# Moving the feed-forward steps to other units of an attention loop: plain units where a new quad begins

## The chip, the cores and the metric

The kernel runs on one core of a Trainium2 chip. The metric is the device time of one execution in microseconds (us); several executions of each kernel are compared, and each also has one profiled execution, from which all rows below come. TensorE does the matrix products (PE in the rows), VectorE and ScalarE the elementwise work (DVE, ACT), GpSimd a few sums (POOL), and SyncE issues transfers (SP). Every engine works through its own list of instructions in order, and engines wait for each other on semaphores only.

## The reference

A transformer layer with modulation, on two batches of 1024 tokens with 256 features:

```python
h = layernorm(x) * (1 + ca) + sa
x = x + ga * attention(h)            # 16 query heads, 8 key heads, head size 16, softmax over 1024 keys
h = layernorm(x) * (1 + cb) + sb
gu = h @ ternary(w_gate_up).T        # 256 -> 2 x 1024
hid = silu(gate) * up
x = x + gb * (rms_norm(hid) @ ternary(w_proj).T)
```

The scale and shift vectors come from a small product with the condition; the two feed-forward weights are rounded to three levels per group of 64.

## The kernel before, in words

The tokens are cut into four blocks of 512. After a preparation (weights transposed, queries and keys projected for all blocks), TensorE, ScalarE and VectorE each run a function `turn(i, ffn)` once per block (L1068, L726, L1644). A turn has 32 units: four groups of four heads (quads) times eight tiles of 128 keys. In unit u TensorE makes the scores of that tile in two halves (`scores(i, u, 0)` and `scores(i, u, 1)`, L932), ScalarE takes the exponential of each half (L735), and TensorE weighs the values with the result two units later (`weigh(i, u - LAG)`, L957). The sums of one quad gather in one bank, `pv`, over eight units. Then VectorE takes the quad out of the bank (`take_quad`, L1559): a transposition out of `pv`, which sets `pv_copied`, then a reciprocal, a product and, for every second quad, one more transposition. The first `weigh` of the next quad, in units 10, 18 and 26 (and in unit 2 of the next block), overwrites the bank and so waits for `pv_copied` (L966). `take_quad` stands in VectorE's units 9, 17 and 25 (`AT_ATTN`).

During block i the feed-forward part of block i - 1 is done in between, by tables of units. Units 2 to 8 do the output projection, the second layer norm and the modulation: `modulate2` (L1584) in VectorE's units 7 and 8 writes the operand `h2`. Sixteen feed-forward steps follow, in the units of `AT_FFN` (L380). Step s is, on TensorE, `gate_up(s)` (L999, eight products into `gu_ps`) and `project(s - 1)` (L1013, four products into `pj_ps`); on ScalarE a tanh after the two exponentials of the unit (L739); on VectorE `ffn_step` (L1598): two operations that make `hid` (L1605, L1608) and two that split it in a high and a low part (L1312, L1313); on GpSimd the squares. `gate_up(s)` waits until `hid` of step s - 1 is made, since that frees `gu_ps`; `project(s - 1)` waits for the split. Steps 0 to 7 belong to the first half of the tokens, 8 to 15 to the second. `project(8)` overwrites `pj_ps` and waits for `pj_free`, which VectorE sets in `leave_pj` (L1615), placed by `AT_LEAVE`. `sum_squares` (L1027) stands in the units `AT_RMS`, the pieces of `finish` (L1622) in `AT_FINISH`.

A unit on TensorE is normally: first half of the scores, weigh, second half of the scores, then the step. In a unit of `AT_TOGETHER` both halves of the scores come ahead of the weigh. In a unit of `AT_NEW_QUAD` (10, 18, 26) the order is its own: first half of the scores, `gate_up`, second half, `project`, and the weigh last (L1072 to L1079).

Ahead of the turns every engine reads a flag that VectorE computes (L1389) and branches on it (L1250); `keep_warm` (L784) makes products of no use into a bank, at the start and in the last block.

Of the kernel before, what the change touches and what calls it, by code (L numbers as in the profile page):

```python
# [37 lines left out]
P = 128  # L38
# [46 lines left out]
def adaln_layer(nc, x, wq, wk, wv, wo, w_gate_up, w_proj, cond, wmod, out):  # L85
# [26 lines left out]
    with ExitStack() as ctx:  # L112
# [7 lines left out]
        ident = sb("ident", [P, P])  # L120
# [56 lines left out]
        wide = sb("wide", [HEADS, 1])  # L177
# [57 lines left out]
        pv_ps = ctx.enter_context(nc.psum_tensor("pv", [P, BQ], F32))  # L235
# [141 lines left out]
        FIRST_GROUPS, LAST_GROUPS = slice(0, 1024 // GROUP), slice(1024 // GROUP, 2048 // GROUP)  # L377
        AT_SCALES = (None, 5, 12)
        AT_W = (24, 26, 28, 29, 30, 31)
        AT_FFN = (10, 11, 12, 13, 14, 15, 16, 18, 19, 21, 22, 23, 24, 26, 27, 28)  # L380
        AT_NEW_QUAD = (10, 18, 26)
        AT_TOGETHER = (3, 8, 11, 12, 13, 14, 15, 16, 19, 22, 23, 24, 27, 28)
        AT_LEAVE = 20
        AT_RMS = (22, 30)
        AT_FINISH = (26, 27, 28)
        AT_LAST_PJ = 30
        REST_WEIGHTS, REST_LN2, REST_H2 = 14, 21, 4
        MOD_ATTN, MOD_REST = (0, 1), (2, 5, 3, 4)
        LAG = 2
# [391 lines left out]
        @block.tensor  # L781
        def _(pe):
            mm, turn_in = nc.tensor.matmul, nc.tensor.transpose
            def keep_warm(products):  # L784


                for _ in range(products):
                    mm(pv_ps[:, 0:P], ident[:], ident[:], start=True, stop=True)  # L788

            pe.wait_ge(ident_made, 1)  # L790
            keep_warm(REST_WEIGHTS)
# [36 lines left out]
            def turn_wo(b):  # L828

                pe.wait_ge(wo_scaled, (b + 1) * KC * KC)  # L830
                bank = (v_ps, xt_ps[:, 1, :])[b]
                for c in range(KC):
                    for o in range(KC):
                        ins = turn_in(bank[:, (2 * c + o) * P:(2 * c + o + 1) * P], wo_gated[:, b, o, c * P:(c + 1) * P],
                                      ident[:])
                ins.then_inc(wo_turned, 1)
# [69 lines left out]
            turn_in(qn_ps[0:1, 0:HEADS], wide[:], ident[0:HEADS, 0:HEADS]).then_inc(flag_turned, 1)  # L906
            pe.wait_ge(h_made, KC * BLOCKS)
            turn_wo(1)

            def value_tile(n, t):  # L910

# [87 lines left out]
            def gate_up(i, s):  # L999
                half, hc = s // HC, s % HC  # L1000
                n = (i - 1) * STEPS + s
                pe.wait_ge(h2_made, i * KC)
                if s:
                    pe.wait_ge(hid_made, n)
                for gu in range(2):
                    for c in range(KC):
                        for part in range(HALVES):
                            ins = mm(gu_ps[:, gu, :], w_gu_t[:, c, gu * H + hc * P:gu * H + (hc + 1) * P],  # L1008
                                     h2[:, c, part, half * HALF:(half + 1) * HALF],
                                     start=(c == 0 and part == 0), stop=(c == KC - 1 and part == HALVES - 1))  # L1010
                ins.then_inc(gu_made, 1)
# [56 lines left out]
            def turn(i, ffn, wide):  # L1068

                for u in range(UNITS):  # L1070
                    scores(i, u, 0, wide)
                    if ffn and u in AT_NEW_QUAD:  # L1072
                        s = AT_FFN.index(u)
                        gate_up(i, s)
                        scores(i, u, 1, wide)
                        if s:
                            project(i, s - 1)
                        weigh(i, u - LAG)
                        continue  # L1079
                    together = ffn and u in AT_TOGETHER  # L1080
                    if together:
                        scores(i, u, 1, wide)
                    if u >= LAG:
                        weigh(i, u - LAG)
                    if u < LAG and ffn:
                        weigh(i - 1, UNITS + u - LAG)
                    if not together:
                        scores(i, u, 1, wide)
                    if ffn and u in AT_FFN:
                        s = AT_FFN.index(u)  # L1090
                        gate_up(i, s)
                        project(i, s - 1)
                    if ffn:
                        if u in AT_WO:
                            project_attn(i, AT_WO.index(u))
                        if u in AT_H2:
                            turn_normed2(i, AT_H2.index(u))
                        if u == AT_LAST_PJ:
                            project(i, STEPS - 1)
                        if u in AT_RMS:  # L1100
                            sum_squares(i, AT_RMS.index(u))
                    elif u == AT_GATE:
                        spread_gate()
                    elif any(u in at for at in AT_VALUES):
                        n = [u in at for at in AT_VALUES].index(True)
                        value_tile(n, AT_VALUES[n].index(u))
                    elif u == AT_TOP:
                        turn_top()
                    elif u == AT_BOUNDS:
                        spread_bounds()  # L1110
                    elif u in AT_W:
                        turn_weights(AT_W.index(u))
# [148 lines left out]
        def _(dve):  # L1261
# [381 lines left out]

            def turn(i, ffn):  # L1644
                for u in range(UNITS):
                    if u in AT_ATTN and u < AT_FFN[0]:
                        take_quad(i, AT_ATTN.index(u))
                    if ffn:
                        if u == AT_ATTN3:
                            take_quad(i - 1, QUADS - 1)  # L1650
                        if u in AT_WO:
                            add_attn(i, AT_WO.index(u))
                        if u == AT_LN2:
                            ln_scale(range(QT))
                            ln_rows(range(QT), lambda t: x1[:, t, :], lambda t: normed[:, t, :], normed2_made)
                            dve.wait_ge(normed2_made, i)
                        if u in AT_H2:
                            modulate2(i, AT_H2.index(u))
                    if ffn and u == AT_LEAVE:
                        leave_pj(i, 0)  # L1660
                    if ffn and u in AT_FFN:
                        ffn_step(i, AT_FFN.index(u))
                    if u in AT_ATTN and u >= AT_FFN[0]:
                        take_quad(i, AT_ATTN.index(u))
                    if ffn:
                        if u in AT_FINISH:
                            finish(i, 0, AT_FINISH.index(u))
                        if u == AT_RMS[1]:
                            leave_pj(i, 1)
                        if u == UNITS - 1 and i < BLOCKS - 1:  # L1670
                            for stage in range(3):
                                finish(i, 1, stage)
                    if ffn:
                        continue
                    for r, units in enumerate(AT_QUANTISE):
                        if u == AT_SCALES[r]:
                            scales(r)
                        for op, at in enumerate(units):
                            if u == at:
                                quantise(r, op)  # L1680
                    if u in AT_VALUES_COPY:
                        copy_values(AT_VALUES_COPY.index(u))
                    if u == AT_GATE_COPY:
                        dve.wait_ge(misc_made, FIRST_GATE + 1)
                        v.tensor_copy(ffn_gate[:].rearrange("p b n -> p (b n)"), misc_ps[:]).then_inc(misc_free, 1)
                    if u == AT_W[0] - 1:
                        bound_weights()
                    if u == AT_TOP:
                        top_weights()
                    if u == AT_BOUNDS:  # L1690
                        copy_bounds()
                    if u == AT_MAKE:
                        make_scales()
                    if u in AT_W:
                        n = AT_W.index(u)
                        dve.wait_ge(misc_made, FIRST_W[n] + 1)
                        src = misc_ps[:].bitcast(BF16)
                        if n < 4:
                            ins = v.tensor_copy(w_gu_t[:, :, n * 4 * P:(n + 1) * 4 * P],
                                                src.rearrange("p (c o) -> p c o", c=KC))  # L1700
                        else:
                            ins = v.tensor_copy(w_pr_t[:, 4 * (n - 4):4 * (n - 3), :].rearrange("p c n -> p (c n)"), src)
                        ins.then_inc(misc_free, 1)
# [92 lines left out]
```

## Time and profile before

| | us |
|---|---|
| median of 3 runs | 413.2 |
| lowest and highest run | 408.64 and 414.71 |
| profiled execution | 407.64 |
| its span, first to last instruction | 405.8 |
| PE busy in the span | 384.9 (95%) |
| ACT busy | 306.8 (76%) |
| DVE busy | 289.0 (71%) |
| POOL busy | 88.2 (22%) |
| one block's turn, e.g. from the first `gate_up` at 136.27 to the next at 218.60 | 82.33 |

The profiled execution lies 5.56 below the median of the runs. Between the span and its time lie 1.84 us. The busy shares are means over stages with different limits; what bounds a stage is read from the rows of that stage. In timelines a row is: start in us, duration in us, engine, line, operation, output and inputs by tile name, how many were merged; at the end, if there is one, the idle time just before and who ended it. Areas are reused, so a tile can carry the name of another (`w_pos` and `w_neg` hold the feed-forward values, `w_stage` holds `h2`).

### The profile page before, as it was taken

What the parts mean: (1) busy time and instruction counts of PE and PEld (TensorE: products, weight loads), DVE (VectorE), ACT (ScalarE), POOL (GpSimd) and SP (SyncE); (2) the same over time, 40 slices, a digit from 0 to 9 for tenths busy, and PEclk for the clock granted to TensorE, in tenths of its full rate; (3) what the DMA queues carried; (4) which work ended last, traced back from release to release, by engine and by line L of the source; (5) the groups of instructions that cost most, each with busy time, mean ns of one, the idle gap of its engine ahead of it and who ended that gap; (6) DMA issues with size and microseconds to landing.
All of it is one profiled execution on the core that took longest, in us unless ns stands there. A gap on an engine that the chain in (4) does not pass through costs nothing.

```text
span 405.8 us, 7335 instructions
## 1 busy us (share of the span) xinstructions
PE 384.9 (95%) x2746; PEld 168.3 (41%) x2746; DVE 289.0 (71%) x687; ACT 306.8 (76%) x377; POOL 88.2 (22%) x128
## 2 busy tenths in 40 slices
PE   7999899999999999999999999999999999999993
PEld 7663433222333344443323444433334434347462
DVE  4979899968545767668566676676657656768995
ACT  2446499999888888888889788789698887841660
POOL 3044000000000043344100442432004425320330
PEclk9999999999999999999999999999999999999998
DMA  7944990000000202020300000002000000000001
GB/s 247 358 160 140 284 256 29 0 21 22 0 21 0 60 1 61 2 59 2 111 0 22 0 22 0 21 2 72 2 0 2 0 2 2 2 26 2 26 3 55
DMA packets 17799, 21.23 MB, mean 52 GB/s; under 512 B 2016, under 2 KB 15072, under 8 KB 17760
## 3 DMA queue, kind: packets, MB, share of 16 engines
q1 hardware_dynamic: 16480, 18.62, 15.3%
q0 software_dynamic: 480, 1.57, 1.1%
q10 hardware_dynamic: 800, 0.53, 0.4%
q8 instruction: 24, 0.39, 0.4%
q14 instruction: 15, 0.12, 0.1%
HBM read 13.90 MB, written 6.82 MB: 51 GB/s over the span
## 4 chain that ended last, share of the span: by engine, by line
PE 76%; ACT 10%; DVE 8%; issue 4%; DMA 2%; SPq 0%; DVEq 0%; ACTq 0%
PE pv L968 25%; PE scores L953 13%; PE ffn L1008 12%; ACT probs L735 9%; PE ffn L1022 6%; PE scores L867 4%; PE scores L1164 2%; PE pv L867 2%; DMA w_gu_t<-in_L_attn_wv_dram 2%; PE misc L985 1%; PE ffn L985 1%; PE misc L916 1%; PE ffn L895 1%; PE ffn L953 1%; PE scores L825 1%
## 5 line engine op out<-in xcount | busy, mean ns | idle before, releaser
L735 ACT ACTIVATE probs<-scores 128x1024 f32<-128x1024 f32 x235 | 229.1, 1033 | 35.1 <-PE scores L953 34.6
L968 PE MATMUL pv<-probs,v_all 128*32 128x512 f32 x1024 | 136.4, 604 | 1.1 <-DVE pv_squares L1564 0.8
L953 PE MATMUL scores<-q_wide_op,k_wide_op 48*128 48x512 f16 x470 | 81.5, 384 | 5.8 <-ACT probs L735 3.5
L953 PEld LDWEIGHTS scores<-q_wide_op,k_wide_op 48*128 48x128 f16 x470 | 19.7, 93 | 91.2 <-ACT probs L735 61.0
L1605 DVE SCALAR_TENSOR_TENSOR w_neg<-w_pos,ffn 128x256 f32<-128x256 f32 x48 | 20.2, 421 | 45.8 <-ACT w_pos L739 45.6
L1008 PE MATMUL ffn<-w_stage,w_gu_t 128*128 128x256 f16 x384 | 50.2, 274 | 1.4 <-DVE w_stage L1313 0.8
L1008 PEld LDWEIGHTS ffn<-w_stage,w_gu_t 128*128 128x128 bf16 x384 | 33.7, 98 | 38.0 <-issue 33.0
L632 POOL TENSOR_TENSOR w_neg<-w_pos 128x256 f32<-128x256 f32 x42 | 27.4, 653 | 85.1 <-DVE w_pos L1608 85.1
L629 POOL TENSOR_TENSOR w_neg<-w_pos 128x256 f32<-128x256 f32 x6 | 4.0, 668 | 157.9 <-DVE w_pos L1608 105.2
L968 PEld LDWEIGHTS pv<-probs,v_all 128*32 128x32 f32 x1024 | 20.3, 107 | 39.7 <-issue 33.3
L1313 DVE TENSOR_TENSOR w_neg<-w_pos,w_neg 128x256 f16<-128x256 f32 x48 | 34.4, 716 | 1.6
L633 POOL TENSOR_TENSOR w_neg<-w_neg 128x256 f32<-128x256 f32 x42 | 33.1, 787 | 3.3
L1022 PE MATMUL ffn<-w_pr_t,w_neg 128*128 128x256 bf16 x192 | 29.0, 274 | 0.0
L739 ACT ACTIVATE w_pos<-ffn,tanh_scale 128x256 f32<-128x256 f32 x48 | 22.9, 476 | 7.6 <-PE ffn L1008 7.6
L1608 DVE SCALAR_TENSOR_TENSOR w_pos<-w_neg,hid_scale,ffn 128x256 f32<-128x256 f32 x48 | 23.1, 481 | 1.7
L735 ACT ACTIVATE probs<-ffn 128x1024 f32<-128x1024 f32 x21 | 22.5, 1070 | 0.6 <-PE ffn L953 0.5
L1564 DVE STREAM_TRANSPOSE pv_squares<-pv 128x512 f32<-128x512 f32 x16 | 11.4, 712 | 13.1 <-PE pv L968 13.0
L1022 PEld LDWEIGHTS ffn<-w_pr_t,w_neg 128*128 128x128 f16 x192 | 16.9, 98 | 6.2 <-issue 2.0
L1164 PE MATMUL scores<-w_stage,w_gu_t 128*128 128x512 f16 x64 | 15.2, 380 | 1.0 <-DVE probs L1746 0.9
L1312 DVE CAST w_neg<-w_pos 128x256 f16<-128x256 f32 x48 | 14.1, 293 | 1.7
L788 PE MATMUL pv<-ident 128*128 128x128 f32 x78 | 11.8, 322 | 1.6 <-POOL ident L572 1.6
L707 ACT ACTIVATE probs<-scores 128x512 f16<-128x512 f32 x8 | 4.8, 597 | 10.0 <-PE scores L867 10.0
(234 smaller groups left out, 435.6 us busy)
## 6 DMA issues: line engine op xcount, KB each, us to landing
q_wide_op<-q_scratch SPq DMA_DIRECT2D x32, 96.0 KB, 2.3
k_wide_op<-k_scratch SPq DMA_DIRECT2D x16, 192.0 KB, 3.6
x_sb<-_attn_hidden_states_dram SPq DMA_DIRECT2D x4, 512.0 KB, 8.5
w_stage<-in_L_ffn_w_gate_up_dram SPq DMA_DIRECT2D x2, 1024.0 KB, 13.3
q_scratch<-probs SPq DMA_DIRECT2D x8, 256.0 KB, 3.3
out_dram<-w_stage POOLq DMA_DIRECT2D x6, 256.0 KB, 2.7
w_bf<-in_L_wmod_dram SPq DMA_DIRECT2D x1, 1024.0 KB, 9.1
q_scratch<-probs SPq DMA_DIRECT2D x8, 128.0 KB, 3.4
```

Source lines behind the costliest of these rows:

```text
L632: steps.then(nc.gpsimd.tensor_tensor(hid_sq, hid[:, s % 2, :], hid[:, s % 2, :], ALU.mult))
L633: nc.gpsimd.tensor_tensor(sq_sum[:, half, :], sq_sum[:, half, :], hid_sq, ALU.add).then_inc(hid_squared, 1)
L735: nc.scalar.activation(probs[:, u % RING, p], scores_bank(i, u, p)[:], ACT.Exp).then_inc(probs_made, 1)
L739: nc.scalar.activation(tanh_g[:, s % 2, :], gu_ps[:, 0, :], ACT.Tanh, scale=tanh_scale[:]).then_inc(tanh_made, 1)
L867: ins = mm(dst, lhs, h_bufs[i][:, c, :], start=(c == 0), stop=(c == KC - 1))
L953: ins = mm(scores_bank(i, u, p)[:, e, :], k_op[rows, 2 * g + p, kt * P:(kt + 1) * P], q_op[rows, i % 2, 2 * g + p, :], start=True, stop=True)
L968: ins = mm(pv_ps[32 * h:32 * h + 32, :], v_all[:, i // 2, g, kt, h // 2, :], probs[:, u % RING, h // 2, h % 2, :], start=(kt == 0), stop=( ...
L1008: ins = mm(gu_ps[:, gu, :], w_gu_t[:, c, gu * H + hc * P:gu * H + (hc + 1) * P], h2[:, c, part, half * HALF:(half + 1) * HALF], start=(c = ...
L1022: ins = mm(pj_ps[:, t, :], hid_parts[:, s % 2, part, t * P:(t + 1) * P], w_pr_t[:, hc, :], start=(hc == 0 and part == 0 and t == 0), stop= ...
L1164: ins = mm(scores_ps[s % 2][:, gu, :], w_gu_t[:, c, gu * H + s * P:gu * H + (s + 1) * P], h2[:, c, part, :], start=((c, part) == first), s ...
L1313: v.tensor_tensor(parts[1], src, parts[0], ALU.subtract).then_inc(signal, 1)
L1608: v.scalar_tensor_tensor(hid[:, k, :], silu_g, hid_scale[:], gu_ps[:, 1, :], ALU.mult, ALU.mult).then_inc(hid_made, 1)
```

## The change

`AT_FFN` becomes 11 to 17, 19 to 25, 27 and 28 (sixteen units as before). Units 10, 18 and 26 have no step any more, and units 17, 20 and 25 have one. The order of its own in `AT_NEW_QUAD` is gone: these units now run as plain ones. `AT_TOGETHER` is the steps' units without the first one after each plain unit (11, 19, 27). `AT_LEAVE` goes from 20 to 21 and the first of `AT_RMS` from 22 to 23, one unit later each; on VectorE `take_quad` now always stands ahead of the unit's other work, so in units 17 and 25 ahead of a step. Ahead of the flag five products of `keep_warm` are added, into the scores' bank that the preparation has just left.

```diff
-        AT_FFN = (10, 11, 12, 13, 14, 15, 16, 18, 19, 21, 22, 23, 24, 26, 27, 28)
-        AT_NEW_QUAD = (10, 18, 26)
-        AT_TOGETHER = (3, 8, 11, 12, 13, 14, 15, 16, 19, 22, 23, 24, 27, 28)
-        AT_LEAVE = 20
-        AT_RMS = (22, 30)
+        AT_FFN = (11, 12, 13, 14, 15, 16, 17, 19, 20, 21, 22, 23, 24, 25, 27, 28)
+        AT_TOGETHER = (3, 8, 12, 13, 14, 15, 16, 17, 20, 21, 22, 23, 24, 25, 28)
+        AT_LEAVE = 21
+        AT_RMS = (23, 30)
...
+        REST_FLAG = 5
...
-            def keep_warm(products):
+            def keep_warm(products, bank=pv_ps[:, 0:P]):
...
-                    mm(pv_ps[:, 0:P], ident[:], ident[:], start=True, stop=True)
+                    mm(bank, ident[:], ident[:], start=True, stop=True)
...
             turn_wo(1)
+            keep_warm(REST_FLAG, xt_ps[:, 0, 0:P])
...
                     scores(i, u, 0, wide)
-                    if ffn and u in AT_NEW_QUAD:
-                        s = AT_FFN.index(u)
-                        gate_up(i, s)
-                        scores(i, u, 1, wide)
-                        if s:
-                            project(i, s - 1)
-                        weigh(i, u - LAG)
-                        continue
                     together = ffn and u in AT_TOGETHER
...
                         gate_up(i, s)
-                        project(i, s - 1)
+                        if s:
+                            project(i, s - 1)
...
-                    if u in AT_ATTN and u < AT_FFN[0]:
+                    if u in AT_ATTN:
                         take_quad(i, AT_ATTN.index(u))
...
                         ffn_step(i, AT_FFN.index(u))
-                    if u in AT_ATTN and u >= AT_FFN[0]:
-                        take_quad(i, AT_ATTN.index(u))
```

## Rows read from the trace of the kernel before

**Rows 1.** The page: busy time by engine, and the chain that ended last, by engine.

```profile
PE 384.9 (95%) x2746; PEld 168.3 (41%) x2746; DVE 289.0 (71%) x687; ACT 306.8 (76%) x377; POOL 88.2 (22%) x128
PE 76%; ACT 10%; DVE 8%; issue 4%; DMA 2%; SPq 0%; DVEq 0%; ACTq 0%
```

**Rows 2.** Busy time by stretch: window, length, engines' busy, granted clock (PEclk), DMA.

```profile
48.00:52.00 4.00, 2.57 (x21) 1.58 (x19) 1.96 (x10) 2.08 (x6) 0.00 (x0) 1.00 0.99 313
130.00:190.00 60.00, 59.33 (x472) 24.76 (x464) 40.28 (x88) 50.41 (x62) 20.10 (x28) 1.00 0.12 31
```

**Rows 3.** Timeline of PE, full unit 13 of block 1, up to unit 14's scores.

```profile
144.73 0.61 PE L953 MATMUL scores<-q_wide_op,k_wide_op 48*128 48x512 f16 x4
...
146.27 1.05 PE L1008 MATMUL ffn<-w_stage,w_gu_t 128*128 128x256 f16 x8
147.15 0.60 PE L1022 MATMUL ffn<-w_pr_t,w_neg 128*128 128x256 bf16 x4
147.68 0.61 PE L953 MATMUL scores<-q_wide_op,k_wide_op 48*128 48x512 f16 x4
```

**Rows 4.** Timeline of ACT beside Rows 3: tanh of unit 13, exponentials of 14.

```profile
147.35 0.47 ACT L739 ACTIVATE w_pos<-ffn,tanh_scale 128x256 f32<-128x256 f32 x1 [0.19 <-PE ffn L1008]
148.18 1.94 ACT L735 ACTIVATE probs<-scores 128x1024 f32<-128x1024 f32 x2 [0.35 <-PE scores L953]
```

**Rows 5.** Timeline of DVE beside Rows 3: the step of unit 13.

```profile
147.86 0.42 DVE L1605 SCALAR_TENSOR_TENSOR w_neg<-w_pos,ffn 128x256 f32<-128x256 f32 x1 [0.94 <-ACT w_pos L739]
148.32 0.48 DVE L1608 SCALAR_TENSOR_TENSOR w_pos<-w_neg,hid_scale,ffn 128x256 f32<-128x256 f32 x1
...
149.16 0.71 DVE L1313 TENSOR_TENSOR w_neg<-w_pos,w_neg 128x256 f16<-128x256 f32 x1
```

**Rows 6.** Timeline of PE, end of unit 9 and start of unit 10, block 1.

```profile
135.35 0.65 PE L953 MATMUL scores<-q_wide_op,k_wide_op 48*128 48x512 f16 x4
136.27 1.05 PE L1008 MATMUL ffn<-w_stage,w_gu_t 128*128 128x256 f16 x8 [0.27 <-DVE w_stage L1313]
```

**Rows 7.** Timeline of DVE there: quad 0 leaves the bank.

```profile
136.25 0.72 DVE L1564 STREAM_TRANSPOSE pv_squares<-pv 128x512 f32<-128x512 f32 x1
```

**Rows 8.** Timeline of ACT there: exponentials of units 9 and 10.

```profile
135.78 2.92 ACT L735 ACTIVATE probs<-scores 128x1024 f32<-128x1024 f32 x3 [0.23 <-PE scores L953]
```

**Rows 9.** Timeline, unit 2 of block 2: a quad leaves, the next one's weigh.

```profile
198.41 0.72 DVE L1564 STREAM_TRANSPOSE pv_squares<-pv 128x512 f32<-128x512 f32 x1 [1.59 <-PE pv L968]
...
199.27 1.07 PE L968 MATMUL pv<-probs,v_all 128*32 128x512 f32 x8 [0.17 <-DVE pv_squares L1564]
```

**Rows 10.** Timeline of PE: starts of units 17, 19, 20, 22 and 23.

```profile
156.53 0.39 PE L953 MATMUL scores<-q_wide_op,k_wide_op 48*128 48x512 f16 x2
...
161.27 0.60 PE L953 MATMUL scores<-q_wide_op,k_wide_op 48*128 48x512 f16 x4
...
164.22 0.39 PE L953 MATMUL scores<-q_wide_op,k_wide_op 48*128 48x512 f16 x2
...
168.84 0.61 PE L953 MATMUL scores<-q_wide_op,k_wide_op 48*128 48x512 f16 x4
...
172.23 0.60 PE L953 MATMUL scores<-q_wide_op,k_wide_op 48*128 48x512 f16 x4
```

**Rows 11.** Timeline of DVE, unit 20: the first half leaves `pj_ps`.

```profile
166.33 0.68 DVE L1618 TENSOR_TENSOR w_stage<-ffn,ffn_gate 128x512 f32<-128x512 f32 x1
```

**Rows 12.** Timeline of PE: starts of units 28 and 29, block 1.

```profile
185.81 0.61 PE L953 MATMUL scores<-q_wide_op,k_wide_op 48*128 48x512 f16 x4
...
189.04 0.39 PE L953 MATMUL scores<-q_wide_op,k_wide_op 48*128 48x512 f16 x2
```

**Rows 13.** Timeline: PE ahead of and after the flag; warming products of the last block.

```profile
48.68 0.66 PE L834 MATMUL scores<-ident,attn 128*128 128x128 f32 x4
...
50.76 0.39 PE L953 MATMUL scores<-q_wide_op,k_wide_op 48*128 48x512 f16 x2 [1.43 <-DVE probs L1373]
...
365.93 4.85 PE L788 MATMUL pv<-ident 128*128 128x128 f32 x42
```

## The prediction, made before the changed kernel was run

> **What bounds the kernel now.** I read the page first, then the busy time by stretch, then one unit in the timeline, engine by engine. TensorE is busy in 95% of the span and carries 76% of the chain that ended last [rows 1]; while the feed-forward steps of block 1 run, it is busy for 59.33 of 60 us, at the full granted clock, 1.00 [rows 2]. One full unit shows why. Its scores and weigh take 1.54 (144.73 to 146.27), `gate_up` 0.88, `project` 0.53, then the next unit starts, 2.95 after the first [rows 3]. ScalarE needs 1.94 and 0.47 of that and idles 0.35 and 0.19 [rows 4]. VectorE begins the step 1.59 after the start of `gate_up`, has `hid` ready at 148.80, 2.53 after that start, and the split at 149.87, 3.60 after it [rows 5]. So the loop from `gate_up` over the tanh and `hid` to the next `gate_up` is shorter than the unit, by some 0.4, and TensorE's own work sets the pace. Little idle time is left to be won; what the change adds in waits shows in full.
>
> **What stays.** TensorE has the same 16 steps, 64 halves of scores and 32 weighs in a block. No transfer is moved: SP's loads hang on counts of scores and are wanted a block later, POOL's stores hang on the last piece of `finish`, which keeps its units. Only order and waits change, so I follow TensorE through block 1 from the point where the two orders part, and compare the start of unit 29, 189.04 before [rows 12].
>
> **Units 10 to 12.** Before, TensorE stood free at 136.00, waited 0.27 for `h2`, and ran `gate_up(0)` ahead of the weigh [rows 6]. After, the first weigh of quad 1 comes straight after the scores, and it needs the bank that VectorE empties from 136.25 to 136.97; VectorE had no idle time before that, it came from `modulate2` [rows 7]. From the end of such a transposition to the weigh it took 0.14 (199.13 to 199.27) [rows 9]. So the weigh starts at 137.11 and TensorE idles 1.11. Behind the weigh in its queue stand the second half of unit 10's scores and all of unit 11. ScalarE cannot use the time: its three exponentials end at 138.70 before only because the second scores of unit 10 came at 137.25 [rows 8]; now they come at 138.11. Then 0.57 for two halves, 1.00 for the weigh, 0.32, and `gate_up(0)` at 140.00, ending after 0.98 at 140.98. With exponentials 0.94 apart, the last of unit 11 ends near 141.5 and holds the second scores of unit 12 for 0.3; the tanh follows, `hid` is ready near 142.9, `gate_up(1)` starts at 143.04, 0.2 late, and unit 13 at about 144.5.
>
> **Units 13 to 19.** Five full units of 2.95 [rows 3] reach 159.25. In unit 17 `take_quad` now stands ahead of `ffn_step(6)`. Step 5's split ends 0.65 into `gate_up(6)`; the transposition is through at 1.37 and the weigh may start at 1.51, while TensorE reaches it at about 1.7, so the wait of the new quad is hidden here. The step behind it is late by about 1.3, and the plain unit 18 covers that, as no step follows for 4.6; without that cover the 1.3 would stand on the path. Units 18 and 19 are a plain unit and one with separate scores, as 20 and 21 were: 168.84 - 164.22 = 4.62. The old pair 17 and 18 took 161.27 - 156.53 = 4.74 [rows 10], so 0.12 is won here, and again at 26. Unit 20 starts at 163.87.
>
> **Units 20 and 21.** After a unit with separate scores the tanh stands behind a late exponential; by the same steps `hid` is 0.07 late and its split 0.1, so unit 20 takes 3.12 and ends at 166.99. Then comes the term that I had to work out: `leave_pj`. Before, it ran in a unit without a step, done at 167.01, well ahead of unit 22 at 168.84 [rows 10, 11]. Now it stands on VectorE behind `ffn_step(8)`: 3.60 after `gate_up(8)` [rows 3, 5] plus 0.68 [rows 11] and two hand-overs of some 0.06 is 4.40. `project(8)`, which waits for it, is due at 3.05 + 0.88 = 3.93. TensorE idles 0.47; queued behind are all scores of unit 22, and so ScalarE. Bounds: nothing if VectorE gets to it between steps, 0.7 if it comes whole; I take 0.47, since VectorE's queue is in order. Unit 22 starts at 170.41.
>
> **Units 22 to 28.** One unit of 2.95, one of 3.39 with the sum of squares (172.23 - 168.84, [rows 10]), two of 2.95, a pair of 4.62, one of 3.12: 170.41 + 19.98 = 190.39. Unit 28 took 3.23 before [rows 12], partly behind a piece of `finish` that now has the step-free unit 26. Against 189.04 that is 1.35 later in each of three blocks, 4.1. Bounds: 0.5 per block if the wait at unit 10 alone remains, 1.95 if half of the 1.3 in unit 17 also shows; 1.6 to 5.9.
>
> **The flag.** 21 warming products took 4.85, so five take 1.16 [rows 13]. TensorE idles 1.43 there, from 49.34 to 50.76 [rows 13], in which it waits for the flag and branches. The products end at 50.50 if the branch goes on beside them, and push it back by up to 1.16 if it starts after them. Between 0 and 1.16 I take 0.3, nearer the hidden end. What the idle does to the clock: nothing in this execution, 1.00 over the stretch in which TensorE is busy for 2.57 of 4 us [rows 2].
>
> The Trainium skill, page "TensorE: Matmul & The Clock Gate", section "A second HAM failure mode: psum-queue depth-cycling", says that many short idles between groups of matmuls can make the clock swing between its levels; here the row of the flag speaks against it. By the row the new waits cost only themselves; by that rule they would also cost clock, the last rival below.
>
> **Sum.** 4.1 + 0.3 = 4.4. Against the profiled execution, 405.8 of span and 1.84 around it, that gives 412.0. It lies 5.56 below the median of the runs, 413.2, and no row shows what the other executions spend there. I therefore put the sum on the mean of the four executions, (407.64 + 408.64 + 413.2 + 414.71) / 4 = 411.05: 415.4. With the bounds, 1.6 to 7.0, on 407.64 and 413.2 the ends are 409.2 and 420.2.
>
> **Rivals.**
> *The waits are absorbed.* ScalarE or VectorE turns out to have the slack to hide the waits at units 10 and 21, and only the gains stay: twice 0.12 and up to 0.2 at unit 28, 0.4 per block. For: before, the same bank changes without a row of its own in unit 2 cost 0.17 [rows 9]. Against: there VectorE was idle 1.59 before it, at unit 10 it is not [rows 7]. 411.05 - 1.2 = 409.9.
> *The clock at the flag.* In some executions the idle of 1.43 lets the clock fall, which would explain runs 1 to 7 above the profiled one, and the five products fill it. Then every execution is like the lowest run: 408.64 + 4.4 = 413.0. For: the spread. Against: the clock in the rows is 1.00 [rows 2]. The section "HAM oscillation — how this bites in real kernels" of the same page of the Trainium skill says that long enough idle re-throttles TensorE; no run here shows it.
> *Slower: the clock falls at unit 10.* TensorE idles 1.11 and then waits on ScalarE and VectorE; if the granted clock drops to the lower of its levels there, TensorE's work up to unit 13 (about 7 us) takes up to twice as long: up to 7 more per block. It decides from 1.3 per block on, as 4.4 and 3.9 make 2%. With 4 per block: 415.4 + 12 = 427. Against: the 1.43 at the flag with no fall [rows 2, 13].
>
> **Chances.** Forecast 0.58, absorbed 0.15, clock at the flag 0.22, clock at unit 10 0.05. The forecast's own range is 412 to 420; with the two rivals below it the range is 409 to 420. A difference under 2%, 8.3 us, is about what this measurement can tell from none. Faster by more than that (under 404.9) needs absorbed waits and the clock at once: 0.04. Slower (over 421.5) is the last rival and the tail of the forecast: 0.08. Within: 0.88.
>
> **What would show it.** In the changed trace: an idle of about 1.1 ahead of the weigh of unit 10 with the transposition as releaser, three times; one of about 0.5 ahead of `project(8)`; no wait for the bank in units 18 and 26; a block of about 83.7 in place of 82.33. Wrong, if the block is 82.3 or less, if VectorE reaches quad 0 before 136.25, if the first scores come clearly after 51.1, or if the clock falls below 1.00 inside a block.

## The result, and the profile after

The changed kernel takes 412.28 us (median of 20 runs, 409.96 to 413.34); the kernel before, run beside it, 408.75 (20 runs, 407.01 to 414.77). The ratio is 1.0066 [1.0042, 1.0091], some 2.7 us, so it is slower by less than 2%. The ratio leaves disturbed runs out, and gives less than the medians of all, which lie 3.53 apart; the lowest runs lie 2.95 apart. Of the three runs that the forecast had, two, 413.2 and 414.71, lie where the experiments below show executions with a lower mean granted clock of TensorE.

The forecast was 415.4, in the range 409 to 420. That the change would cost time, and less than 2%, came true. Two of its numbers did not: the base on which the sum was put, and the size of the sum.

The page of the changed kernel, busy time by engine and the chain that ended last, is to be laid beside [rows 1]:

```profile
PE 388.3 (95%) x2756; PEld 170.5 (42%) x2756; DVE 289.1 (70%) x687; ACT 306.5 (75%) x377; POOL 88.3 (21%) x128
PE 72%; ACT 11%; DVE 9%; issue 4%; DMA 2%; SPq 0%; DVEq 0%; ACTq 0%
```

TensorE has ten entries more and still 95% of its span, yet its share of the chain fell from 76% to 72%: more of the path now runs over waits for ScalarE and VectorE. How much that is, the chain shows best at places that both kernels pass alike: the first output projection of blocks 1, 2 and 3 and the projection after the last block (start us, us, what). First the kernel before:

```profile
118.41 1.92 PE misc L985 x8
200.67 1.99 PE misc L985 x8
283.00 1.99 PE misc L985 x8
364.10 1.15 PE scores L1127 x4
```

and the changed kernel:

```profile
119.57 1.92 PE misc L986 x8
202.78 1.99 PE misc L986 x8
286.06 1.99 PE misc L986 x8
368.11 1.15 PE scores L1121 x4
```

From the first row to the last it is 245.69 before and 248.54 after: 2.85 more in three blocks, 0.95 each (82.26, 82.33 and 81.10 became 83.21, 83.28 and 82.05). This difference is the measure in the experiments below; over kernels whose blocks are the same code it repeats within 0.02, where executions of one kernel spread by several us. The rest of the span's 4.8 (410.6 against 405.8) lies outside the blocks: 1.16 ahead of the first row, and 0.79 behind the last. The windows (window, length, busy PE, PEld, DVE, ACT and POOL, granted clock, DMA share, GB/s) show what happened there, first in the kernel before:

```profile
10.00:20.00 10.00, 9.41 (x50) 6.36 (x51) 9.14 (x37) 5.08 (x9) 0.00 (x0) 1.00 1.08 359
```

then in the changed one:

```profile
10.00:20.00 10.00, 9.57 (x46) 6.07 (x46) 9.18 (x36) 4.62 (x9) 0.00 (x0) 0.83 1.08 359
48.00:52.00 4.00, 3.68 (x33) 3.29 (x33) 2.39 (x10) 1.35 (x5) 0.00 (x0) 1.00 0.86 296
130.00:190.00 60.00, 58.09 (x460) 24.19 (x459) 38.78 (x84) 50.02 (x61) 19.04 (x27) 1.00 0.12 31
400.00:402.00 2.00, 2.00 (x15) 1.89 (x15) 0.88 (x2) 0.24 (x1) 0.00 (x0) 0.69 0.00 0
```

From 10 to 20 us, in code that the change does not touch, the profiled execution had 0.83 of the clock where the profile of before had 1.00: six products of the preparation (L867) took 4.07 in place of 2.81; they began 0.10 earlier, which leaves the 1.16 ahead of the first row. At 400 to 402 it had 0.69, while TensorE's last work in the profile of before ran at 1.00 up to its end near 399. The stretch that the change is about, 130 to 190, has 1.00 as in [rows 2], and TensorE is busy there for 58.09 in place of 59.33: the new waits.

### The profile page after: what moved, and what is told of

Read it like the earlier page. It is cut to its first block, busy times and chain, and to the rows that moved or that the text cites. A ratio compares the mean times of both kernels' runs of the same rounds, so it can differ in the third digit from the quotient of the medians.

```text
span 410.6 us, 7355 instructions
## 1 busy us (share of the span) xinstructions
PE 388.3 (95%) x2756; PEld 170.5 (42%) x2756; DVE 289.1 (70%) x687; ACT 306.5 (75%) x377; POOL 88.3 (21%) x128
## 4 chain that ended last, share of the span: by engine, by line
PE 72%; ACT 11%; DVE 9%; issue 4%; DMA 2%; SPq 0%; DVEq 0%; ACTq 0%
PE pv L969 23%; PE scores L954 12%; ACT probs L735 10%; PE ffn L1009 10%; PE ffn L1023 5%; PE scores L867 4%; PE scores L1158 2%; PE pv L867 2%; DMA w_gu_t<-in_L_attn_wv_dram 2%; PE misc L986 1%; PE ffn L986 1%; PE misc L917 1%; DVE pv_squares L1558 1%; PE ffn L895 1%; PE ffn L954 1%
## 5 line engine op out<-in xcount | busy, mean ns | idle before, releaser
L788 PE MATMUL pv<-ident 128*128 128x128 f32 x78 | 10.8, 304 | 1.6 <-POOL ident L572 1.6
```

## The experiments

**Where the kernel's executions stand.** The first question was the base: the kernel before again, unchanged.

> The kernel before, run once more, for the clock of each of its runs. Its 20 runs lay in two groups, 12 from 407.0 to 408.8 and 7 from 412.4 to 414.8, one between. Theory A (the clock makes the groups): the runs of the upper group show a lower mean granted clock, by about 0.01 or more, and the same ratio 1.000 on average. Theory B (something else, such as transfers, makes them): the clock is the same in both groups.

Measured: 408.18 (407.05 to 413.98, 12 runs), ratio 0.9982 [0.9944, 1.002], and the blocks 245.69 as before. Runs with a mean granted clock of 0.996 or 0.997 took 407.05 to 407.28, those with 0.991 to 0.993 took 408.15 to 408.61, and the two with 0.98 took 411.22 and 413.98; the profiled one, 407.25 with 0.991, is the one exception. So the spread goes with TensorE's clock, though not by it alone (the two at 0.98 lie 2.76 apart), and the usual execution of before lies at 407 to 409, not at 411.

**The products ahead of the flag.** One run puts them, and nothing else of the change, into the kernel before; another takes them out of the changed one.

```diff
 # e1_before_flag, on the kernel before
+        REST_FLAG = 5
...
-            def keep_warm(products):
+            def keep_warm(products, bank=pv_ps[:, 0:P]):
...
-                    mm(pv_ps[:, 0:P], ident[:], ident[:], start=True, stop=True)
+                    mm(bank, ident[:], ident[:], start=True, stop=True)
...
             turn_wo(1)
+            keep_warm(REST_FLAG, xt_ps[:, 0, 0:P])
 # e2_after_noflag, on the changed kernel
-            keep_warm(REST_FLAG, xt_ps[:, 0, 0:P])
```

> The kernel before with the five warming products ahead of the flag and nothing else. Theory A (the waits in the blocks make the loss, the products are hidden): first scores 2.08 after the last transposition ahead of the flag, as before; the lowest runs at 407, ratio to before 1.000. Theory B (the idle at the flag lets the clock fall in the upper group of runs): the upper group, 412.4 to 414.8, is gone or much thinner, mean ratio about 0.995. Theory C (the products are a cost): lowest runs near 408, ratio 1.003.

> The changed kernel without the five products. Theory A: the profiled block stays at 83.28 from one last-quad weigh to the next, the lowest runs stay at 410.0. Theory B (the flag and the clock): an upper group comes back, 5 to 6 above the lowest runs, so up to 415.5 to 417.5, in about a third of the runs. Theory C (the products are a cost): about 1 faster, lowest near 409.

Measured for the first: 408.34 (407.19 to 410.6, 12 runs), ratio 1.0014 [0.9988, 1.004]; blocks 245.70. The timeline of TensorE at its flag (start us, us, engine line op out<-in xcount [idle before <-releaser]):

```profile
48.55 0.66 PE L835 MATMUL scores<-ident,attn 128*128 128x128 f32 x4
49.05 1.28 PE L789 MATMUL scores<-ident 128*128 128x128 f32 x10
50.64 0.39 PE L955 MATMUL scores<-q_wide_op,k_wide_op 48*128 48x512 f16 x2 [0.32 <-issue]
```

From the last products ahead of the flag to the first scores it is 50.64 - 48.55 = 2.09, and 50.76 - 48.68 = 2.08 without them [rows 13]. The products run in the time of the branch; they cost nothing. The median hardly moved either, 408.34 against 408.67 beside it, and the mean ratio of 0.995 that theory B gave did not come; what is missing is the upper end of the runs (12 of them, none above 410.6).

The second run: 415.53 (409.99 to 418.93, 8 runs), ratio 1.009 [1.0043, 1.0138]; its blocks take 248.56, and its lowest run 409.99, as with the products. Four of its eight runs, 417.51 to 418.93, had a mean clock of 0.967 to 0.971. Its profile, an execution of 412.82, shows where such a fall begins; the timeline of TensorE:

```profile
52.20 0.39 PE L953 MATMUL scores<-q_wide_op,k_wide_op 48*128 48x512 f16 x2 [1.43 <-issue]
```

and the windows behind that idle:

```profile
50.00:52.00 2.00, 0.76 (x6) 0.49 (x5) 0.93 (x3) 1.35 (x5) 0.00 (x0) 1.00 1.02 350
52.00:54.00 2.00, 1.80 (x10) 1.05 (x12) 1.17 (x4) 1.29 (x2) 0.00 (x0) 0.73 0.98 334
54.00:56.00 2.00, 2.00 (x10) 1.03 (x6) 1.97 (x2) 2.00 (x3) 0.00 (x0) 0.50 0.94 241
56.00:58.00 2.00, 2.00 (x14) 0.54 (x13) 1.97 (x3) 1.67 (x3) 0.00 (x0) 0.91 1.10 232
```

TensorE was busy for 0.76 of two us and then idle up to 52.20; from 54 to 56 the clock was 0.50, the lower of its two levels, 1.2 GHz. The same idle stands in the profile of before with 1.00 behind it [rows 2, 13], so it does not let the clock fall each time. The Trainium skill, page "TensorE: Matmul & The Clock Gate", section "HAM oscillation — how this bites in real kernels", has TensorE's clock fall behind an idle that is long enough. A fall behind an idle is what this profile shows, 0.50 after 1.43 of idle; but the section's rule is for longer idles, and here the measurement decides.

In this profile the fall cost 1.31: from the first scores to the first output projection it is 121.17 - 52.20 = 68.97, against 119.57 - 51.91 = 67.66 in the changed kernel. With the products the top of the spread is missing: of the 92 runs of the seven kernels that have them and ran more than once, one lies more than 4 above its kernel's lowest run (e5 below, 411.8), while of the 102 runs of the kernel before beside them 30 do. Without products are also e0 (2 of 12), this run (4 of 8) and e6 below (1 of 12), and e6 shows that twelve runs are few. How the products do it is not shown in full: the four upper runs of e2 lie 7.5 to 8.9 above its lowest, far more than 1.31, and none of them was profiled.

**Only the two plain units.** Units 18 and 26 as in the change, unit 10 as before, with the leaving at unit 20 as before.

```diff
-        AT_FFN = (10, 11, 12, 13, 14, 15, 16, 18, 19, 21, 22, 23, 24, 26, 27, 28)
-        AT_NEW_QUAD = (10, 18, 26)
-        AT_TOGETHER = (3, 8, 11, 12, 13, 14, 15, 16, 19, 22, 23, 24, 27, 28)
+        AT_FFN = (10, 11, 12, 13, 14, 15, 16, 17, 19, 21, 22, 23, 24, 25, 27, 28)
+        AT_NEW_QUAD = (10,)
+        AT_TOGETHER = (3, 8, 11, 12, 13, 14, 15, 16, 17, 22, 23, 24, 25, 28)
...
-                    if u in AT_ATTN and u < AT_FFN[0]:
+                    if u in AT_ATTN:
...
-                    if u in AT_ATTN and u >= AT_FFN[0]:
-                        take_quad(i, AT_ATTN.index(u))
```

> The kernel before with the units 18 and 26 alone made plain (steps in 17 and 25 instead, quads taken ahead of a step there); unit 10 keeps its own order with gate_up ahead of the weigh, the hand-over of the first half stays in the step-free unit 20, no products at the flag. Theory A (the loss is the wait at unit 10 and the hand-over in unit 21, the rest of the change is a gain): a block is 0.3 to 0.4 shorter than 82.33, about 81.95, so 1 to 1.2 faster in all, ratio 0.997. Rival (a quad taken ahead of a step delays VectorE, and that is the loss): a block of 82.6 or more, ratio 1.002 or more.

Measured: 408.28 (405.95 to 410.92, 12 runs), ratio 0.9997 [0.9968, 1.0025]. The median cannot tell 1.2 us; the chain can:

```profile
118.27 1.92 PE misc L985 x8
200.13 1.99 PE misc L985 x8
282.06 1.99 PE misc L985 x8
362.76 1.15 PE scores L1127 x4
```

The blocks sum to 244.49, 1.20 less than before, 0.40 in each, and the middle one took 81.93 where 81.95 was expected. So two of the three plain units are a gain, and what the rest of the change loses is 2.85 + 1.20 = 4.05.

**What unit 10 loses.** VectorE empties the bank of quad 0 between the two halves of `modulate2`, so that the transposition comes ahead of the split that stood in its way.

```diff
+            def empty_bank(i, g):
+                dve.wait_ge(pv_used, i * UNITS + KT * (g + 1))
+                v.transpose(pv_squares[:]..., pv_ps[:]).then_inc(pv_copied, 1)
 # take_quad
+                if g or not i:
+                    empty_bank(i, g)
 # modulate2, behind its first operation
+                if c == 1:
+                    empty_bank(i, 0)
```

> The changed kernel with one move on VectorE: the transposition of quad 0 out of the bank stands between the first operation of the second modulation and its split, so ahead of 1.1 of VectorE's work. Theory A (TensorE's 1.11 at unit 10 is VectorE being late): the wait falls from 1.11 to about 0.28, a block from 83.28 to about 82.45, 2.5 faster in all than the changed kernel, ratio to the kernel before about 1.000 to 1.001. Rival (the wait is hidden time that ScalarE's exponentials would take anyway): the wait falls, but a block stays above 83.0.

Measured: 409.86 (408.6 to 410.46, 12 runs), ratio 1.0026 [1.0014, 1.0037]; blocks 246.85, 1.69 less than the changed kernel. The wait fell from 1.11 to 0.43 and not to 0.28, TensorE's timeline:

```profile
138.05 1.06 PE L969 MATMUL pv<-probs,v_all 128*32 128x512 f32 x8 [0.43 <-DVE pv_squares L1555]
```

Behind it ScalarE is the late one: five exponentials without a pause, in its timeline, first of block 1, then the tanh of block 2.

```profile
137.41 4.92 ACT L735 ACTIVATE probs<-scores 128x1024 f32<-128x1024 f32 x5 [0.23 <-PE scores L954]
142.21 0.49 ACT L739 ACTIVATE w_pos<-ffn,tanh_scale 128x256 f32<-128x256 f32 x1
...
224.81 0.49 ACT L739 ACTIVATE w_pos<-ffn,tanh_scale 128x256 f32<-128x256 f32 x1
```

VectorE's first operation of the step, in the same two blocks:

```profile
142.79 0.42 DVE L1605 SCALAR_TENSOR_TENSOR w_neg<-w_pos,ffn 128x256 f32<-128x256 f32 x1 [3.12 <-ACT w_pos L739]
...
225.75 0.42 DVE L1605 SCALAR_TENSOR_TENSOR w_neg<-w_pos,ffn 128x256 f32<-128x256 f32 x1 [3.47 <-ACT w_pos L739]
```

It starts 0.58 after the tanh's start in block 1 and 0.94 after it in block 2, and there alone; that gives 0.35 of the gain back (0.68, 0.33 and 0.68 in the three stretches), so the middle block took 82.95, between the 82.45 of theory A and the 83.0 of its rival. It is no chance of one execution: the two other kernels with this move, e5 and e10 below, have it in block 2 too, 0.94 and 0.92, and no other kernel here has it. The cause of this is open.

**The hand-over at unit 21.** `project(8)`, which waits for `leave_pj`, is put off by a unit, to just ahead of the next `gate_up`.

```diff
+                        if s == HC + 2:
+                            project(i, HC)
                         gate_up(i, s)
-                        if s:
+                        if s and s != HC + 1:
                             project(i, s - 1)
```

> The changed kernel with project(8), the product that waits for the hand-over of the first half, put one unit later, ahead of gate_up(10). Theory A (the wait of 0.23 in the row, with what it pushes back, costs 0.4 per block): no idle ahead of project(8), a block of about 82.9, 1.2 faster than the changed kernel. Rival (VectorE paces this stretch, so the wait comes back at the next gate_up): a block of 83.2 or more.

Measured: 410.62 (408.97 to 411.32, 12 runs), ratio 1.0039 [1.0017, 1.0061]; blocks 247.38, 1.16 less than the changed kernel; the middle block took 82.88, 0.40 less, as expected. In TensorE's timeline the products stand without an idle in the row:

```profile
169.29 1.05 PE L1009 MATMUL ffn<-w_stage,w_gu_t 128*128 128x256 f16 x8
170.27 0.60 PE L954 MATMUL scores<-q_wide_op,k_wide_op 48*128 48x512 f16 x4
...
171.81 0.61 PE L1023 MATMUL ffn<-w_pr_t,w_neg 128*128 128x256 bf16 x4
```

**Both.** The edits of e3 and e4 together.

> Both moves in one: quad 0's transposition ahead of the split, and project(8) one unit later. Theory A (two separate waits make the loss): they add up, a block of about 82.05, 0.3 shorter than before, ratio to before about 0.998. Rival (one wait covers the other): a block of 82.4 or more, ratio 1.000 or more.

Measured: 408.72 (407.31 to 411.8, 12 runs), ratio 0.9991 [0.9956, 1.0027]; blocks 245.66. The two savings add up, 1.69 + 1.16 = 2.85 against 2.88 measured, and undo the loss of the change. The middle block took 82.54, not the 82.05 hoped for: it has the late VectorE of e3 as well.

**ScalarE at units 9 to 11.** If its exponentials are what remains of the loss there, shorter ones show it. In one kernel on e3 and one on the changed kernel, the exponentials of units 9 to 11 cover half of their columns; the other half of these probabilities is not computed.

```diff
-                        nc.scalar.activation(probs[:, u % RING, p], scores_bank(i, u, p)[:], ACT.Exp).then_inc(probs_made, 1)
+                        cols = slice(0, HALF if ffn and u in (9, 10, 11) else BQ)
+                        nc.scalar.activation(probs[:, u % RING, p, :, cols], scores_bank(i, u, p)[:, :, cols],
+                                             ACT.Exp).then_inc(probs_made, 1)
```

> The changed kernel with quad 0's transposition ahead of the split, and with the exponentials of units 9 to 11 over half of their columns; the other half of the probabilities is left as it was, so that part of the softmax is not computed. Block with full exponentials: 82.95. Theory A (once VectorE is early, ScalarE's exponentials hold units 10 to 12): a block of 82.5 or less, and ScalarE idles in that stretch. Rival (TensorE's own order holds it): 82.9 or more.

> The changed kernel with only the short exponentials of units 9 to 11, the transposition where it was; the other half of the probabilities of those units is not computed. Block with full exponentials: 83.28. Theory A (VectorE being late and ScalarE are two limits one behind the other, TensorE's wait of 1.11 comes first): the wait at unit 10 stays 1.11, the idle of 0.3 at unit 12 goes, a block of about 83.0. Rival (ScalarE alone holds the stretch): 82.6 or less.

Measured in one execution each (408.54 and 410.98): blocks 246.14 on e3, 0.71 less, and 247.86 on the changed kernel, 0.68 less. The middle block is 82.72 in the first, which lies between the two bounds set for it and decides neither way, and 83.05 in the second, as expected. In the second the weigh still waits 1.15 for VectorE, and the scores of unit 12, which took 0.89 in the changed kernel, run without an idle inside:

```profile
138.68 1.06 PE L971 MATMUL pv<-probs,v_all 128*32 128x512 f32 x8 [1.15 <-DVE pv_squares L1560]
...
142.51 0.61 PE L956 MATMUL scores<-q_wide_op,k_wide_op 48*128 48x512 f16 x4
```

ScalarE was late behind the wait, by some 0.23 a block. In the first ScalarE idles in that stretch, as its theory A has it. Shorter exponentials in the kernel before were not run; its scores of that stretch, in unit 11, show no such idle (0.60).

**A version that beats both.** e8 is e6 with the five products ahead of the flag; e9 has besides it six more near the start, where the changed kernel's profile had a clock of 0.83.

```diff
 # e8: e6, and
+            keep_warm(REST_FLAG, xt_ps[:, 0, 0:P])
 # e9: e8, and
+            keep_warm(4)                      # ahead of the wait for wkv_in
+            keep_warm(2, misc_ps[:, 0:P])     # behind turn_x(0)
```

> The kernel before with units 18 and 26 made plain and the five products ahead of the flag; unit 10 and the hand-over as before. Theory A (two gains add up: 0.40 per block from the profile of the two plain units, and no fall of the clock after the flag): a block of 81.93, lowest runs at 405.9, none above 410, ratio to before 0.993 to 0.996. Rival (the products do nothing for the spread): runs at 411 and more in a quarter of the executions, ratio 0.997 or more.

> The same kernel with four more products ahead of the wait for the key and value weights (TensorE idles 0.84 to 1.26 there) and two after the first tokens are turned (idle 0.43 to 0.59). Theory A (the second group of the changed kernel's runs, 2.3 above the first, comes from a fall of the clock at 12 to 15 us, as in its profile): the granted clock is 1.00 from 10 to 20 us, and the spread of the runs falls under 1.5, median about 406. Rival (the products add to the start, or the fall comes elsewhere): median as without them, 407 or more.

Measured: e8 408.06 (406.17 to 409.16, 12 runs), ratio 0.9962 [0.9935, 0.9989]; e9 406.93 (405.88 to 408.81, 12 runs), ratio 0.9949 [0.9918, 0.9979]; blocks 244.49 and 244.50. Both are faster than the kernel before by some 1.5 to 2 us, so by less than 2%, and than the changed one by 4 to 5. Between the two the intervals overlap. e8 came out as its theory A has it, a lowest run of 406.17 and none above 410; the median of e9 lies between the 406 expected and the 407 of the rival. The window from 10 to 20 us in e8:

```profile
10.00:20.00 10.00, 9.75 (x36) 5.98 (x36) 8.88 (x36) 3.37 (x6) 0.00 (x0) 0.66 1.08 358
```

and in e9, with one near its end:

```profile
10.00:20.00 10.00, 9.86 (x56) 7.02 (x56) 8.79 (x36) 5.25 (x10) 0.00 (x0) 1.00 1.08 359
390.00:400.00 10.00, 9.01 (x64) 6.67 (x61) 8.31 (x20) 3.59 (x7) 1.27 (x1) 0.84 0.01 2
```

The products at the start go with a full clock there, but one profile cannot show that they bring it, as the kernel before had 1.00 there without them. The spread of e9's runs, 2.9, missed the 1.5 expected; the fall at 390 to 400 is one reason that the rows show.

## Why the prediction was right and where it was wrong

**Where the sum was put: wrong.** This is the largest part of the miss of 3.12. The step said that no row shows what the other executions spend, and took the mean of four, 411.05; the median of before is 408.75, 2.30 lower. The rows it rested on said that the profiled execution had a clock of 1.00 [rows 2], and its time, 407.64, is indeed among the usual ones: e0's runs at the higher clocks lie at 407 to 409. With 408.75 in place of 411.05 the forecast would have been 413.15. The 412.0 that the sum gives on the profiled execution comes nearest to 412.28, by luck: its base is 1.11 too low and its sum 1.55 too high.

**The clock at the flag: the rival was nearer than the forecast.** The forecast let the idle of 1.43 cost nothing by way of the clock, since the profile showed 1.00. The rival, at 0.22, let the clock fall there in some executions and the products prevent it, and gave 413.0; 412.28 was measured. That a fall can come there, which no run showed then, e2's windows show, and the runs with products lack the upper end. But that its number is nearer is largely luck: its base, 408.64, happens to lie 0.11 from the usual median, and the products alone moved the median by only 0.33 (e1). It also put every execution at the lowest run plus the sum, while the changed kernel's executions still differ, by the clock at 10 to 20 and at 400 to 402 as above.

**The price of the products: 0.3 forecast, 0 measured**, the lower bound. The changed kernel's timeline of TensorE begins here with the flag, and goes on with the rows of block 1 that the next points read:

```profile
49.83 0.66 PE L834 MATMUL scores<-ident,attn 128*128 128x128 f32 x4
50.32 1.28 PE L788 MATMUL scores<-ident 128*128 128x128 f32 x10
51.91 0.39 PE L954 MATMUL scores<-q_wide_op,k_wide_op 48*128 48x512 f16 x2 [0.32 <-issue]
...
138.26 1.06 PE L969 MATMUL pv<-probs,v_all 128*32 128x512 f32 x8 [1.11 <-DVE pv_squares L1558]
...
141.12 1.05 PE L1009 MATMUL ffn<-w_stage,w_gu_t 128*128 128x256 f16 x8
...
144.10 1.03 PE L1009 MATMUL ffn<-w_stage,w_gu_t 128*128 128x256 f16 x8
...
145.63 0.61 PE L954 MATMUL scores<-q_wide_op,k_wide_op 48*128 48x512 f16 x4
...
165.01 0.61 PE L954 MATMUL scores<-q_wide_op,k_wide_op 48*128 48x512 f16 x4
...
168.00 0.60 PE L954 MATMUL scores<-q_wide_op,k_wide_op 48*128 48x512 f16 x4
...
169.53 1.05 PE L1009 MATMUL ffn<-w_stage,w_gu_t 128*128 128x256 f16 x8
170.81 0.61 PE L1023 MATMUL ffn<-w_pr_t,w_neg 128*128 128x256 bf16 x4 [0.23 <-DVE w_stage L1612]
171.35 0.39 PE L954 MATMUL scores<-q_wide_op,k_wide_op 48*128 48x512 f16 x2
```

The first scores were to refute the step if they came clearly after 51.1, and by the letter they did, at 51.91. But 1.15 of that was there ahead of the flag: from 49.83 to 51.91 it is 2.08, as before. The sign was set on a time of the span where it should have been a distance between two rows.

**Units 10 to 19: right.** Less the shift of 1.16 these rows are 139.96 for `gate_up(0)` (140.00 forecast), 142.94 for `gate_up(1)` (143.04), 144.47 for unit 13 (144.5) and 163.85 for unit 20 (163.87). The wait of the first weigh is 1.11, to the hundredth, with the transposition as its releaser; VectorE's timeline has what it waits for:

```profile
136.68 0.69 DVE L1307 TENSOR_TENSOR w_stage<-h_t,w_stage 128x512 f16<-128x512 f32 x1
137.40 0.72 DVE L1558 STREAM_TRANSPOSE pv_squares<-pv 128x512 f32<-128x512 f32 x1
```

The pair of units 18 and 19 took 4.63 (4.62 forecast), and the weighs of the new quads in units 18 and 26 have no idle ahead of them, as forecast.

**Units 20 to 28: the mechanism right, each size too large.** Unit 20 took 168.00 - 165.01 = 2.99 where 3.12 was forecast; unit 21 took 171.35 - 168.00 = 3.35 where the forecast had 2.95 + 0.47 = 3.42; unit 23 took 3.29 (3.39), unit 28 took 3.05 (3.12). Together that is 0.37 a block, which with 0.02 from ahead of unit 20 makes the block +0.95 in place of +1.35, and 2.85 in place of 4.1 for three. The 3.39 was taken over whole from a unit of the old order that follows one with separate scores, and so carried some of that unit's wait; the 0.17 that 3.12 adds to a full unit, for a late `hid` and split, was 0.04 in unit 20 and 0.10 in unit 28. The wait ahead of `project(8)`: from the start of `gate_up(9)` to it is 170.81 - 169.53 = 1.28 in place of 0.88, so 0.40 where 0.47 was forecast. The idle that its row reads, 0.23, is smaller, as the row of `gate_up` counts longer. e4 measured what the hand-over costs by taking it away, 1.16 in three blocks, 0.39 each.

**The other rivals.** "The waits are absorbed" falls: they show in the stretch of [rows 2], and e3 and e4 win them back. "The clock falls at unit 10" falls too: 1.00 from 130 to 190 with one 1.11 inside, and 1.00 from 190 to 360 with the other two. The rule of the Trainium skill that stood beside it, page "TensorE: Matmul & The Clock Gate", section "A second HAM failure mode: psum-queue depth-cycling", would have many such waits cost clock; with the few of this kernel the trace shows no fall.

**Accounts.** The change gains 1.20 at units 18 and 26 (e6), and loses 1.16 at the hand-over (e4) and, by difference, 2.89 at the opening of the steps: of these 1.69 go with the early transposition (e3), some 0.7 with shorter exponentials (e10, e11). Of the half us left, 0.35 is what the late operation of VectorE in block 2 takes back from e3's gain, and which the changed kernel does not have; the last 0.15 was not isolated. The forecast, 412.28 against 415.4, missed by 2.30 of base, 1.25 of block and 0.3 of flag, less some 0.7 by which the medians differ more than the blocks; in the profiled execution the clock at 10 to 20 and at 400 to 402 lies behind that, in the others it was not isolated.

## What to carry to other kernels

Put a predicted difference on the kind of execution that the profile shows, and read from the clock of each run which kind is usual, before a mean over a handful sets the base. A change of several parts is to be priced part by part between places that both kernels pass alike: here a gain of 1.20 and losses of 4.05 came out of one edit, and the gain alone, with products where TensorE idles through a branch, made the better kernel. Where a step moves to a unit that must first have a bank emptied, ask what stands ahead of the emptying in its engine's queue; moving that one operation ahead gave back 1.69 of the net loss of 2.85.

## What the runs showed of the hardware

The clock falls behind one and the same idle of 1.43 in some executions and not in others: 1.00 in the profile of before, 0.50 at 54 to 56 in e2's. It also differs at 10 to 20 us in code that is the same, 1.00, 0.83 and 0.66 in the profiles of before, of the changed kernel and of e8. Ten matmul entries of 1.28 beside a branch delay nothing, 2.09 with and 2.08 without them. And an operation of VectorE that starts 0.58 after its tanh's start in one block starts 0.94 after it in the next, with the same instructions, and does so in each of three kernels; why is open.
